# One-hot rows of tile numbers made one step later, between the scaled attention output and the maxima

### What does this kernel compute?

```python
x = x + xattn(layernorm(x), ctx, ctx)
# experts
probs = softmax(xf @ Wg);  topv, topi = top_k(probs, 2);  gates = topv / sum(topv)
oh   = one_hot(topi.reshape(-1), 8)
pos  = sum(cumsum(oh, axis=0) * oh, axis=-1) - 1      # place of the token in its expert
keep = pos < cap                                      # cap = 1076
expert_in[dest] = xf;  h = gelu(expert_in @ W1 + b1);  y = h @ W2 + b2
x = x + sum over the two choices of gate * keep * y[dest]
```

### What does the change do?

The loop that makes the one-hot rows of tile numbers leaves the end of `route` and becomes a function of its own, `tile_numbers`. VectorE calls it for chunk j - 1 in the next step, behind the two multiplications that scale the attention output (`ot`) and ahead of the maxima. The rows of the last chunk are made after all steps, as before. The first routed step (j = 0) makes none.

```diff
@@ dve_step
                 for m in range(2):
                     dve.wait_ge(s["rb_psum"], after(2 * j + m + 1))
                     dve.tensor_tensor(ot[:, m, :], banks[m][:], ou[:, m, :], ALU.mult).then_inc(s["ot_ready"], 1)
+                if j > 0:
+                    tile_numbers(dve, j - 1)
             if a_on:
                 dve.wait_ge(s["negmax"], after(a))
                 maxima(dve, a, 0)
@@ route
             dve.scalar_tensor_tensor(out=lo[:], in0=hi[:], scalar=-float(TT), in1=destf[:], op0=ALU.mult, op1=ALU.add)\
                .then_inc(s["lo_ready"], 1)
+
+        def tile_numbers(dve, j):
+
+            dve.wait_ge(s["hi_ready"], after(j + 1))
             dve.wait_ge(s["tab_psum"], after(j + 1))
             for r in range(TOPK):
                 for i in range(SUB):
                     dve.tensor_scalar(hi_hot[:, SUB * r + i, :], cc[:, C_HI:C_HI + NTILES],
                                       hi[:, SUB * r + i:SUB * r + i + 1], cc[:, C_W + i % 2:C_W + i % 2 + 1],
                                       ALU.is_equal, ALU.mult).then_inc(s["hi_hot"], 1)
@@ def _(dve)
             steps(dve, dve_step)
+            tile_numbers(dve, NCH - 1)
             add_table(dve, NCH)
             finish_table(dve)
```

### What did one profiled run look like?

One profiled execution on the slowest core, in us unless ns is written; L12 is line 12 of the kernel. 1 busy time (PEld: TensorE's weight loads), 2 busy tenths in 40 slices (PEclk: granted clock), 3 DMA queues, 4 the chain that ended last, 5 costly groups with the idle time before them and its releaser, 6 DMA issues.

```text
span 789.7 us, 12181 instructions
## 1 busy us (share of the span) xinstructions
PE 698.5 (88%) x4160; PEld 576.8 (73%) x4160; DVE 451.9 (57%) x1135; ACT 348.7 (44%) x668; POOL 376.0 (48%) x363
## 2 busy tenths in 40 slices
PE   4768799999999987608999999999999999999993
PEld 2334455565555644408999999999999999999993
DVE  3675388878888666462554735536446464364431
ACT  2125153544535434024555545455454545554551
POOL 1530113413143135054475775766757667666643
PEclk8779899999999998657999999999999999999997
DMA  5679837766784736114151251522403425122222
GB/s 189 165 148 233 220 61 177 199 153 139 170 236 82 176 72 222 43 42 152 26 158 24 45 144 22 155 32 33 147 20 80 116 29 159 41 33 45 39 32 25
DMA packets 57330, 84.58 MB, mean 107 GB/s; under 512 B 20825, under 2 KB 45331, under 8 KB 54973
## 3 DMA queue, kind: packets, MB, share of 16 engines
q1 hardware_dynamic: 42053, 65.67, 30.5%
q0 software_dynamic: 14784, 17.47, 13.3%
q10 hardware_dynamic: 432, 0.66, 0.2%
HBM read 41.82 MB, written 20.68 MB: 79 GB/s over the span
## 4 chain that ended last, share of the span: by engine, by line
PE 35%; POOL 11%; issue 6%; DVE 2%; ACT 0%; DMA 0%; POOLq 0%; DVEq 0%; ACTq 0%
PE bank L1084 18%; PE bank L1068 15%; POOL out L1236 5%; POOL xin L1211 4%; POOL b2g L1227 2%; DVE ys L1170 1%; PE bank L1052 1%; DVE hl L1180 0%; DMA xin<-rows,near 0%; ACT hh L1126 0%; POOL near L1203 0%; ACT hf L1126 0%; DVE xl L1157 0%; POOLq L1236 0%; ACT xh L1114 0%
## 5 line engine op out<-in xcount | busy, mean ns | idle before, releaser
L1180 DVE TENSOR_TENSOR hl<-hf,hh 128x360 fp32r<-128x360 f32 x192 | 114.5, 602 | 194.8 <-ACT hf L1126 194.8
L1236 POOL DMA_INDIRECT out<-ys,near x72 | 131.9, 1832 | 131.4 <-DVE ys L1170 108.1
L1126 ACT ACTIVATE hh<-bank,b1s 128x360 fp32r<-128x360 f32 x192 | 107.8, 561 | 195.5 <-issue 100.2
L1084 PE MATMUL bank<-w2h,hh 128*120 128x256 f32 x576 | 162.4, 282 | 3.9 <-DVE ys L1170 3.4
L1084 PE MATMUL bank<-w2l,hh 128*120 128x256 f32 x576 | 162.0, 281 | 0.0
L1084 PE MATMUL bank<-w2h,hl 128*120 128x256 f32 x576 | 161.9, 281 | 0.0
L1211 POOL DMA_INDIRECT xin<-rows,near x72 | 97.1, 1349 | 27.5 <-issue 19.5
L1084 PEld LDWEIGHTS bank<-w2h,hh 128*120 128x120 f32 x576 | 104.6, 182 | 6.4 <-issue 5.3
L683 ACT ACTIVATE pr<-bank 102x512 f32<-102x512 f32 (+1 forms) x96 | 55.8, 592 | 117.4 <-PE bank L520 117.0
L1126 ACT ACTIVATE hf<-bank,b1s 128x360 f32<-128x360 f32 x192 | 106.2, 553 | 0.0
L1084 PEld LDWEIGHTS bank<-w2l,hh 128*120 128x120 f32 x576 | 104.7, 182 | 0.0
(11 more groups left out here) (125 smaller groups left out, 988.8 us busy)
## 6 DMA issues: line engine op xcount, KB each, us to landing
qs<-qh SPq DMA_DIRECT2D x96, 128.0 KB, 2.5
w1raw<-w SPq DMA_DIRECT2D x8, 1024.0 KB, 4.8
w2raw<-w SPq DMA_DIRECT2D x8, 1024.0 KB, 8.4
qs<-ql SPq DMA_DIRECT2D x48, 128.0 KB, 2.5
rows<-row SPq DMA_DIRECT2D x8, 528.0 KB, 3.4
xt<-x SPq DMA_DIRECT2D x8, 512.0 KB, 6.2
xr<-x SPq DMA_DIRECT2D x8, 512.0 KB, 5.2
out<-x SPq DMA_DIRECT2D x8, 512.0 KB, 3.1
```

Source lines behind the costliest of these rows:

```text
L1084: mm = pe.matmul(YB[t][0:TT, 0:D], h_[:, m % NH, TT * t:TT * t + TT], w_[eo][:, m, :], start=first, stop=final)
L1126: act.activation(h_[:, m % NH, 0:n], HB[at % 3][:, 0:n], ACT.Gelu_apprx_tanh, bias=b1s[:, e, m:m + 1]).then_inc(s[ready], 1)
L1180: dve.tensor_tensor(hl[:, m % NH, 0:n], hf[:, m % NH, 0:n], hh[:, m % NH, 0:n], ALU.subtract)\
L1236: pool.indirect_dma_start(out[:, :], bass.IndirectOffsetOnAxis(ap=near[eo][:, 3 * c + t:3 * c + t + 1].bitcast(U32), axis=0), ys[0:TT, y0, ...
```

### How fast was the old version?

| what | value |
| --- | --- |
| time, median of 3 runs | 792.0 us (790.82 to 792.05) |
| the profiled execution's own time | 791.45 us |
| its span | 789.7 us |
| TensorE (PE) busy | 698.5 us, 88% |
| VectorE (DVE) busy | 451.9 us, 57% |
| ScalarE (ACT) busy | 348.7 us, 44% |
| GpSimd (POOL) busy | 376.0 us, 48% |
| one-hot rows, first and last start | 117.6 and 339.4 us |

### What happened to the run time?

Slower: a run takes 1.6% more time than it did.

The changed kernel took 805.31 us, the median of four runs (804.82 to 805.74), against 792.02 us for the kernel before (790.82 to 794.63): a ratio of 1.016, with a 95% interval of 1.0141 to 1.0179, so about 13 us slower. The profiled execution took 804.82 us, its span is 803.0 us against 789.7.

The account below looks back on a forecast made before the run. The prediction took the attention stage as VectorE and TensorE handing work to each other, neither running free. Five steps lose 8.5 us, the last two gain 3.5: net 5 us slower, 797.0 us, range 793.5 to 801.0 (8 in 10).

Parts of the forecast that it names:

- TensorE's work shifts by what the maxima start later: Attention steps with maxima: TensorE works in order, so the output projection and what follows shift by the maxima's delay.
- little is gained where the rows were taken away, at the end of a step: End of a step: the reciprocal's lag, up to 1.4 us, is mostly hidden; its spread waited only 0.48 us.
- the last two steps, which have no maxima, gain about 3.5 us: Last two attention steps: rows fall largely under VectorE's wait for the output projection; 3.5 us gained.
- about 2 us from the spread's wait in each of the two: Last two attention steps: about 2 us back at the spread's wait in each, less some 0.5 us.
- each gets 2.0 us longer less 0 to 0.5 us gained at the spread, about 1.7 us, so 8.5 us in all: Five steps with both moved rows and maxima: each about 1.7 us longer, 8.5 us in all.
- the length of the rows, carried over unchanged from the old place: Between scaled output and maxima: the eight one-hot rows were taken at 2.06 us, their length at the step's end.
- The way to the other side: Later slack in each step absorbs the second maxima pair's wait, only spread waits count: about 788 us; chance of faster 0.07.

### Why was the prediction right in its direction and wrong in its size?

The prediction was 797.0 us with a range of 793.5 to 801.0; measured were 805.31 us, against 792.02 before. The direction held, and so did the reason given for it, that TensorE's work shifts by what the maxima start later. The size did not, as two costs of the new place were missing.

The main cause: in the five steps that have both, VectorE makes the eight one-hot rows ahead of the score maxima for which TensorE is already waiting. With nothing changed but their place, behind the first two pairs of maxima, the kernel took 789.49 us instead of 805.31, and TensorE's weight load waited 0.62 us there instead of 4.46.

Point by point:

- That little is gained where the rows were taken away, at the end of a step, held. The spread (the matmuls that lay out the reciprocals, behind the query projection) began 0.64 us sooner in the first of the five steps (5.17 us after the start of the query projection before, 4.53 after) and no sooner in the third (4.53 and 4.52), 2.1 us over all five.
- That the last two steps, which have no maxima, gain about 3.5 us came near, but not by the path that was forecast. From the spread in the first of them to the finished table they took 59.25 us before (286.47 to 345.72) and 56.39 after (303.49 to 359.88), 2.9 us less, and the wait ahead of that spread shrank by 1.25 us (2.07 to 0.82): 4.1 us. The forecast had about 2 us from the spread's wait in each of the two. Each gave 1.25 or 1.26 us (in the second 5.32 to 4.06), and most of the rest is the first spread itself, which took 1.98 us at a granted clock of 1.00 instead of 3.47 at 0.55. No term stood for that, so the closeness of the sum is in part luck. With the rows moved in these two steps alone the kernel took 786.67 us against 792.44.
- The step that failed was "each gets 2.0 us longer less 0 to 0.5 us gained at the spread, about 1.7 us, so 8.5 us in all" for the five steps with maxima. From the query projection of the first to the spread behind the fifth they took 168.64 us before (117.83 to 286.47) and 186.10 after (117.39 to 303.49): 17.5 us more, twice the forecast. Two costs were missing from the term.
- The first was the length of the rows, carried over unchanged from the old place. There they took 2.06 us; in the new place GpSimd adds a bias of 128x1024 numbers at the same time in three steps of five, and the instruction for one of the eight rows then lasts 2333 ns, until that addition is done. The group takes 3.93 us, 2.0 us more in each of three steps, 6.1 us. With the addition made to wait for the rows, they took 1.89 or 1.90 us in every step and the kernel 798.15 us. The trace of the kernel before could have told: in the first, third and fifth step it has the addition at 125.95 to 128.31, 191.81 to 194.16 and 258.45 to 260.80 us, just behind the scaling of the attention output (begun at 124.27, 190.41 and 256.24, 1.45 us long), where the rows were to go.
- The second was what the wait does to the work behind it. With TensorE's matmuls idle for 3.63 us in the first of the five steps, the granted clock over the output projection behind them was 0.56, and that projection, sixteen matmuls, took 6.33 us instead of 3.62; over the five steps it took 7.0 us more. With the wait filled by extra matmuls it took 3.61 or 3.62 us in all five, at a clock of 1.00. The Trainium skill's page "TensorE: Matmul & The Clock Gate", section "What's actually happening", puts it so: "the default state is throttled, and activity releases the throttle"; the two runs agree.
- The sum is then 15.1 us (the rows ahead of the projection, collisions among them) and 7.0 us (the clock) less 2.1 us (earlier spreads) and 1.25 us (the shorter wait of the spread behind the fifth step, 0.82 us instead of 2.07), 18.8 us; 17.5 are measured. Of the rest, about 1 us is a query projection of the kernel before that began 1.25 us after the rows (183.47, 184.72) where those of the first two steps began 0.21 us after them, behind a stretch with a granted clock of 0.84 (172 to 183 us). That is chance of one execution: the kernel with the rows moved in the last two steps alone does the same work there, ran that stretch at 1.00 and began its query projection 0.21 us after the rows (183.59, 183.80).
- The way to the other side, that slack later in the step takes up the wait, did not come: the steps grew by what the projection came later and by what it took longer. From its end to the next query projection the first step took 20.17 us before and 20.19 after.

How the 13 us divide is firm for the place as a whole: the kernels with the rows moved in all seven steps and in the last two alone differ by 18.6 us (805.31, 786.67), all of it from the five steps. The collision and the clock are each shown by a run, but they are not independent: without the collision the idle time in the first step was 1.60 us instead of 3.63, and the projection was slow in only two steps of five, though one step that became fast had had no collision. One figure for each of the two is thus an account of this trace.

### What carries over to other kernels?

An operation that moves does not keep its length: ask what the other engines run at the new place, above all whether GpSimd has a long operation on SBUF there. A delay in front of TensorE's next work costs its own length and may cost the clock of the work behind it, so a wait that TensorE already has is the last place to put something; behind that wait, beside a long run of matmuls, the same operations were nearly free (789.49 us against 805.31, and against 786.67 with these operations left at the end of the step before).

### What did the runs show of the hardware?

The collision depends on what GpSimd does. Beside the bias addition (two tensors in, 2.39 us) one of VectorE's eight one-hot instructions lasted 2333 ns. Beside GpSimd's own one-hot rows (`lo_hot`, 128x120, 573 to 690 ns each in the kernel before at 183.8 us), VectorE's eight took 306 to 377 ns each and 2.02 us together, against 1.90 us alone. There neither side blocked the other for the length of an operation, and the reason is open. By the rule of the Trainium skill's page "SBUF — State Buffer", section "Who interferes with whom", the second to issue would wait in full here as well; the measurement differs from it, and it decides.

The fall of the clock isn't told by the idle time alone: in the changed kernel, the two steps without a collision had matmuls idle for 0.52 and then 0.81 us ahead of the output projection in one, for 0.45 and then 0.90 us in the other, and the projection took 5.05 us (granted clock 0.71) in the first and 3.62 us (1.00) in the second. What told the two apart is not shown.
